# A wait for all issued transfers behind every sixth indirect DMA of a chunk, in four graph layers

### What is the reference?

```python
x = _layernorm(x + _L0_gnn_ref(x, edge_index, edge_weight1, edge_attr_3, edge_attr_5, L0_gnn_W))
x = _layernorm(x + _L1_gnn_ref(x, edge_attr_2, L1_gnn_weight, edge_index))
x = _layernorm(x + _L2_gnn_ref(x, edge_index, edge_attr_2, L2_gnn_g, L2_gnn_mu, L2_gnn_sigma, L2_gnn_root, L2_gnn_bias))
x = _layernorm(x + _L3_gnn_ref(x, edge_weight, edge_attr_3, edge_index, L3_gnn_w1, L3_gnn_b1, L3_gnn_w2, L3_gnn_b2))
# in each layer, with its own message function:
...
src, dst = edge_index[0], edge_index[1]
msg = message(x[src], edge attributes, weights)     # 400000 x 32
out = segment_sum(msg, dst, num_segments=12500)
# layer 1 has source and target the other way round: x[dst] is read, sums go to src
```

### What was edited?

Behind the transfers with t = 5, 11, 17 and 23 of a chunk GpSimd waits until the semaphore of the chunk's buffer has reached the count of all transfers issued so far, and then does one `held(e)`. It is put into the issue loops of all four layers; the other engines' programs are untouched.

```diff
--- before.py
+++ after.py
@@ -1890,6 +1890,14 @@
                 e.indirect_dma_start(
                     blk[j % 6], None, dblk, bass.IndirectOffsetOnAxis(ap=bidx[:, j:j + 1], axis=0)).then_inc(sem(f"bg{j % 6}"), 16)
 
+        FEW = 6
+
+        def few_out(e, name, before, t):
+
+            if t % FEW == FEW - 1 and t < T - 1:
+                e.wait_ge(sem(name), before + 16 * (t + 1))
+                held(e)
+
         def gpsimd_chunk1(e, c, i, k):
             s4 = k % 4
             e.wait_ge(dv.h, v1(c, "adr"))
@@ -1899,6 +1907,7 @@
             for t in range(T):
                 e.indirect_dma_start(
                     pay_d, bass.IndirectOffsetOnAxis(ap=S1.adr[s4][:, t:t + 1], axis=0), S1.pay[s4][:, 33 * t:33 * t + 33], None).then_inc(sem(f"sc{s4}"), 16)
+                few_out(e, f"sc{s4}", (0 if i is None else i * 400) + (416 if k == 4 else 16), t)
 
         def gpsimd_spread(e):
             barrier(e, "gpsimd")
@@ -1938,6 +1947,7 @@
             for t in range(T):
                 e.indirect_dma_start(
                     L3.gb[s][:, t], None, T3_d, bass.IndirectOffsetOnAxis(ap=L3.idx[s][:, t:t + 1], axis=0)).then_inc(sem(f"g3_{s}"), 16)
+                few_out(e, f"g3_{s}", (nth4(i, k) - 1) * 400, t)
 
         def gpsimd_edges3(e):
             e.wait_ge(sem("st_t3"), 64)
@@ -1957,6 +1967,7 @@
                 e.indirect_dma_start(
                     L0.gb[s][:, t * 128:(t + 1) * 128], None, T0_d,
                     bass.IndirectOffsetOnAxis(ap=L0.idx[s][:, t:t + 1], axis=0)).then_inc(sem(f"g_{s}"), 16)
+                few_out(e, f"g_{s}", (nth4(0 if i is None else i, k) - 1) * 400, t)
 
         def gpsimd_edges0(e):
             for s in range(4):
@@ -1979,6 +1990,7 @@
                         e.indirect_dma_start(
                             L2.gb[k][:, t * 96:(t + 1) * 96], None, T2_d,
                             bass.IndirectOffsetOnAxis(ap=L2.idx[k][:, t:t + 1], axis=0)).then_inc(sem(f"g_{k}"), 16)
+                        few_out(e, f"g_{k}", i * 400 + 400 * of0(k), t)
 
         def gpsimd_ends_of(e, layer):
             barrier(e, "gpsimd")
```

### What does the profiler show before the change?

The page is one execution under the profiler, slowest core; times in us unless marked ns, Lnnn a source line. Parts: engine busy times, 40 slices in busy tenths (PEclk is TensorE's granted clock), DMA queues, the critical chain, the costliest instruction groups (busy, mean ns, idle before and its releaser), DMA issues. The chain is left out here.

```text
span 17426.6 us, 139122 instructions
## 1 busy us (share of the span) xinstructions
PE 6259.5 (36%) x33487; PEld 5029.5 (29%) x33487; DVE 12254.2 (70%) x15713; ACT 3280.4 (19%) x5336; POOL 12957.7 (74%) x13715
## 2 busy tenths in 40 slices
PE   1000000000444444444330000000006888888885
PEld 0000000000333333333320000000005777777774
DVE  5666666664899999999663233223227999999996
ACT  0000000000222222222541111111102222222221
POOL 6777777777677777777757777777777777777776
PEclk8555555555777777777665555555558999999997
DMA  4333333331111111111332222222221222222221
GB/s 103 97 96 96 97 97 97 97 97 47 28 28 28 28 28 28 28 28 25 130 130 59 59 58 58 58 59 58 59 53 44 56 54 55 54 53 56 53 56 35
DMA packets 744244, 1076.69 MB, mean 62 GB/s; under 512 B 375703, under 2 KB 508493, under 8 KB 731294
## 3 DMA queue, kind: packets, MB, share of 16 engines
q0 software_dynamic: 417376, 477.82, 11.7%
q1 hardware_dynamic: 250851, 398.14, 8.1%
q10 hardware_dynamic: 75736, 197.70, 3.1%
HBM read 684.92 MB, written 389.48 MB: 62 GB/s over the span
## 5 line engine op out<-in xcount | busy, mean ns | idle before, releaser
L1939 POOL DMA_INDIRECT s_arena<-d_t,s_arena x3125 | 3097.5, 991 | 971.3 <-issue 949.6
L1900 POOL DMA_INDIRECT d_pay<-s_arena x3125 | 3032.2, 970 | 998.1 <-issue 931.7
L1979 POOL DMA_INDIRECT s_arena<-d_t,s_arena x3125 | 2962.2, 948 | 1032.5 <-issue 952.0
L1957 POOL DMA_INDIRECT s_arena<-d_t,s_arena x3125 | 2953.0, 945 | 979.4 <-issue 951.5
L1651 PE MATMUL psall<-s_arena 128*128 128x500 bf16 x1875 | 834.1, 500 | 4373.5 <-DVE psall L881 3584.2
L992 DVE TENSOR_TENSOR s_arena<-s_arena,psall 128x2400 f32<-128x2400 f32 x125 | 332.0, 2656 | 2713.4 <-DMA s_arena<-d_t,s_arena 2713.4
L1758 PE MATMUL psall<-s_w2r,s_arena 128*128 128x384 f32 x4750 | 1728.3, 494 | 16.5 <-DVE s_arena L1091 7.0
L1651 PEld LDWEIGHTS psall<-s_arena 128*128 128x128 bf16 x1875 | 222.1, 118 | 4790.7 <-DVE psall L881 3654.8
L1758 PEld LDWEIGHTS psall<-s_w2r,s_arena 128*128 128x128 f32 x4750 | 1427.6, 315 | 117.8 <-DVE s_agg L1081 48.7
L1840 PE MATMUL psall<-s_tails,s_mfix 128*128 128x32 f32 x6 | 1.9, 411 | 3974.2 <-DVE s_tails L1200 3974.2
L1100 DVE TENSOR_REDUCE s_arena<-s_arena 128x64 f32<-128x1024 f32 x1000 | 1397.4, 1408 | 0.2 <-DVEq L1064 0.2
(11 more groups left out here) (303 smaller groups left out, 17417.3 us busy)
## 6 DMA issues: line engine op xcount, KB each, us to landing
s_arena<-d_t,s_arena POOLq DMA_INDIRECT x9375, 2.5
d_scan<-s_arena ACTq DMA_DIRECT2D x375, 400.0 KB, 2.5
s_arena<-d_ew SPq DMA_DIRECT2D x126, 800.0 KB
s_arena<-d_pay SPq DMA_DIRECT2D x33, 1650.0 KB, 6.8
d_inj<-s_agg SPq DMA_DIRECT2D x125, 400.0 KB, 3.9
s_arena<-d_inj SPq DMA_DIRECT2D x125, 400.0 KB, 3.4
d_pay<-s_arena POOLq DMA_INDIRECT x3125, 2.2
d_fold<-s_arena ACTq DMA_DIRECT2D x33, 1250.0 KB, 4.8
```

Source lines behind the costliest of these rows:

```text
L1900: e.indirect_dma_start(pay_d, bass.IndirectOffsetOnAxis(ap=S1.adr[s4][:, t:t + 1], axis=0), S1.pay[s4][:, 33 * t:33 * t + 33], None).then_ ...
L1939: e.indirect_dma_start(L3.gb[s][:, t], None, T3_d, bass.IndirectOffsetOnAxis(ap=L3.idx[s][:, t:t + 1], axis=0)).then_inc(sem(f"g3_{s}"), 16)
L1957: e.indirect_dma_start(L0.gb[s][:, t * 128:(t + 1) * 128], None, T0_d, bass.IndirectOffsetOnAxis(ap=L0.idx[s][:, t:t + 1], axis=0)).then_i ...
L1979: e.indirect_dma_start(L2.gb[k][:, t * 96:(t + 1) * 96], None, T2_d, bass.IndirectOffsetOnAxis(ap=L2.idx[k][:, t:t + 1], axis=0)).then_inc ...
```

### How long did it take before?

| | us busy in the stretch | share of the stretch |
|---|---|---|
| whole span: GpSimd | 12957.7 | 74% |
| whole span: VectorE | 12254.2 | 70% |
| whole span: TensorE matmul | 6259.5 | 36% |
| layer 0, 300 to 4200 us: GpSimd / VectorE | 2929.72 / 2713.40 | 75% / 70% |
| layer 1, 4400 to 8300 us: GpSimd / VectorE | 2932.97 / 3645.73 | 75% / 93% |
| layer 2, 9000 to 12800 us: GpSimd / VectorE | 2828.47 / 1168.98 | 74% / 31% |
| layer 3, 13200 to 17200 us: GpSimd / VectorE | 3059.58 / 3871.75 | 76% / 97% |

### Faster or slower?

Run time went up by 24.0%.

The changed kernel takes 21,620.78 us (median of 8 runs, 21607.36 to 21629.85) against 17,430.75 us before (8 runs): a ratio of 1.2404, 95% interval 1.239 to 1.2417. That is 4,190 us slower, 2.1 us for each of the 2,000 waits. The direction was as forecast, the size was not: 2,900 us were predicted, and the time lies 720 us above the upper end of the range.

What follows compares the result with a forecast made beforehand. GpSimd's back-to-back indirect transfers (busy plus issue) were taken to bound all four edge layers; 2,000 waits at about 1.45 us add 2,900 us (2,500 to 3,500) to the kernel, predicting 20,350 us, range 19,930 to 20,900.

Steps and rivals of the forecast that it cites:

- The direction: Whole kernel: the added waits make it slower, chance 0.98; faster 0.01, the same 0.01.
- That GpSimd's time is the kernel's time: All four edge layers: GpSimd sets the pace, so time added inside a chunk is on the path, none absorbed.
- That a wait costs 1.45 us: Each of 2,000 waits: next transfer starts about 2.7 us after the last, 1.45 us later than today.
- The first term: End of layer 2: from the last gather's start to the start of VectorE, which waits for it, 2.53 us.
- The second term: GpSimd's own wake-up, taken from its wait for VectorE: 0.28 us, part of it already in the 2.53.
- That all layers cost much the same: Four layers' 2,000 waits: about 1.45 us each; the spread, landing in 2.2 us, may lose 1.25.
- That a drained queue makes issue faster: Rival: 0.30 us issue is a too-full queue; draining saves 3,750 us, giving about 16,600 us; one in a hundred.
- The row that the prediction leaned on for this: Sign against the full-queue rival: after an idle of 2.21 us a transfer takes as long as ever.

### Why the direction was right and the size too small

**The main cause.** 2,000 times GpSimd now stands still until the transfer it issued last has landed, and then needs 0.75 us more to start the next. Each wait costs 2.1 us, 4,190 us in all, because in these layers GpSimd issues transfers back to back and sets the pace. With the same waits at the same places, asking for transfers that had landed already, the kernel took 17,424.56 us against 17,425.03 before: a wait that finds its work done is free, and the standing still is all of it. With waits behind every third transfer instead of every sixth it took 25,440 us, again 2.0 us per wait, so the price is the latency of one landing with the restart behind it, and not the emptying of a queue.

**That GpSimd's time is the kernel's time: right.** The idle time in front of the four layers' transfers grew by 4,147 us and the span by 4,185 us. VectorE, 97% busy in layer 3 before, followed the slower pace and hid nothing.

**That a wait costs 1.45 us: wrong, and this is the step that failed.** The prediction put the next transfer's start 2.7 us after the last one's: 2.53 us until VectorE starts on a landed gather, and about 0.2 us for GpSimd's wake-up, taken from a place where GpSimd waits for VectorE (0.28 us). The first term held: VectorE, waiting for a gather in layer 2 after the change, started 2.52 us after the gather's start, and GpSimd's count, the instruction `held` that carries each new wait, ran 2.4 us after one. The second term was mis-sized: from the count to the next transfer's start GpSimd took 0.75 us behind gathers and 0.78 us behind scatters, not 0.2. In layer 2 the next gather started 3.16 us after the last one, not 2.7. Taken by layers, the undisturbed waits cost 2.08, 1.77, 1.97 and 2.00 us (the last with layer 3's large load cut down), on average 0.5 us more than 1.45: some 1,010 of the 1,290 us missing. Layer 3's load, told below, adds about 240, and the transfers' longer busy time 38. With layer 2's newest transfer left in flight the undisturbed waits fell from 2.27 to about 1.06 us, nearly the 1.25 us of one pitch: landing and restart simply add.

The right size stood in the trace before the change, in rows that the prediction looked past. At the end of layer 0 GpSimd waits once for VectorE and once for an indirect DMA of its own (from that timeline):

```profile
4133.13 0.13 DVE L1205 TENSOR_TENSOR s_frow<-s_frow,psall 128x32 f32<-128x32 f32 x1
4133.53 1.01 POOL L1990 DMA_INDIRECT d_scan<-s_frow,s_fe  x1 [2.15 <-DVE s_frow L1205]
4136.51 1.03 POOL L2002 DMA_INDIRECT s_agg<-d_scan,s_endi  x1 [1.97 <-DMA d_scan<-s_frow,s_fe]
```

Behind VectorE the transfer starts 0.27 us after the end (4133.26 to 4133.53). Behind its own store GpSimd stands idle for 1.97 us, against 2.01 us (938.1 / 466) in layer 1 after the change, where the transfers are scatters too. 2.0 us of idle time instead of 0.3 for the scatters, and some 0.3 us more for the gathers (landing 2.4 to 2.5 us instead of 2.2), would have given 500 x 1.7 + 1,500 x 2.0 = 3,850 us.

The difference is not that one wait is for VectorE and the other for a DMA. At the end of layer 1 GpSimd's next transfer waits for VectorE's L1212 (timeline from 8937 to 8943 us):

```profile
8936.85 2.73 DVE L1212 MEMSET s_agg<- 125x3200 f32 x1 [5.39 <-ACTq L159]
8940.46 1.13 POOL L1996 DMA_INDIRECT s_agg<-d_fold,s_endb  x1 [22.77 <-DVE s_arena L1215]
```

L1212 ends at 8939.58 and the transfer starts 0.88 us later. (The row names L1215, the last instruction of VectorE before; the kernel waits for L1212.) What goes with the length is where the wait stands. At 4133.53 the transfer carries its wait itself. At 4136.51 and 8940.46 an instruction of GpSimd's queue ahead of it carries the wait, and in the changed kernel the count does. In the view of line 2002 for 4134 to 4136.6 us it is the first of two register moves, which runs as soon as the store has landed, 0.8 us ahead of the transfer:

```profile
L2002 POOLq MOVE  x2: 29/34/38, 4135.7 to 4136.3; - x2
```

So the prediction took its 0.28 us from a wait of the other form. No run put one wait in both forms, so that the form is the cause is a reading of these rows and not tried.

The Trainium skill, "DMA: Bandwidth & Descriptors", section "Anatomy of one DMA — SWDGE (gpsimd) path", puts a fixed cost of about 2.0 us on a DMA that GpSimd issues, most of it the confirmation that the last byte is in memory. The trace agrees in kind: a landing took 2.2 to 2.5 us here (medians by layer), within 0.1 us the same behind three transfers as behind six. The Trainium skill, "Perfetto Trace Analysis", section "DMA Instruction — SWDGE (GPSIMD)", says that such an instruction ends in the profile when its descriptors are written, not when the data are there. The trace agrees: the bars are 0.95 us long, and the landing comes 1.5 us later.

**That all layers cost much the same: wrong for layer 3.** Its waits cost 2.48 us each, some 250 us more in all than layer 2's. Once per chunk a wait took about 4.4 us instead of 2.1, a few microseconds behind an 800 KB load of edge weights that SyncE issues. With that load cut to 50 KB (4 partitions filled instead of 64), layer 3's waits cost 2.00 us, as layer 2's did with 2.01, and the whole kernel was about 220 us faster. Before the change GpSimd stood still for no single gather in the middle of a chunk, so a late one could pass unnoticed there; that is argued and was not tried. A sign of it stood in the trace before, right behind the store at 12994.08 that the prediction read its wake-up from:

```profile
12992.73 0.50 SPq L2113 DMA_DIRECT2D s_arena<-d_ew  x1
...
13003.46 1.03 POOL L2002 DMA_INDIRECT s_agg<-d_scan,s_endi  x1 [8.37 <-DMA d_scan<-s_frow,s_fe]
```

L2113 is that load, issued 1.35 us ahead of the store and 1.2 us behind another of its kind, and GpSimd then stood idle for 8.37 us until the store had landed, where the same wait at the end of layer 0 took 1.97 us. The Trainium skill, "DMA: Bandwidth & Descriptors", section "Queues, rings and completion order", says that every DMA engine takes turns among the queues that have work for it, one packet at a time. The run fits that, with a gather some 2.3 us late beside the load, but shows no single packets.

**That a drained queue makes issue faster: rightly given one chance in a hundred.** Between waits the transfers start 1.25 us apart as before, with 0.30 us of idle time, with batches of six and of three. So the pitch does not come from a full queue. The row that the prediction leaned on for this, a busy time of 1.01 us after an idle of 2.21, is of a transfer of another kind than the gathers of 0.94 us, so it does not show this; the batches do.

### What carries over to other kernels?

Price a wait by one of the same form somewhere else in the trace. Here a transfer that carried its wait itself started 0.27 us behind VectorE, and one whose wait stood on an instruction ahead of it 0.77 to 0.88 us after what it waited for, whether that was a DMA or VectorE; GpSimd behind its own DMA stood idle 2.0 us in all. On an engine that issues back to back, a wait for its newest transfer costs landing and restart each time. A wait for transfers several pitches old costs nothing (17,424.56 against 17,425.03 us), and leaving just one in flight took the undisturbed waits from 2.27 to about 1.06 us. Once somebody waits for single transfers, large loads on other queues begin to matter.

### What did the runs show of the hardware that was not expected?

- GpSimd started its next indirect DMA 3.16 us after the start of the one it waited for, where VectorE started 2.52 us after the start of a gather of the same kind. GpSimd's count behind the wait ran as early as VectorE; 0.75 us of the 3.16 lie between that count and the next transfer.
- A wait on a semaphore that has its count already, and the count behind it, cost GpSimd no measurable time between running transfers: some 2,000 of them changed the kernel by -0.5 us.
- One 800 KB load issued a few microseconds earlier by another engine delayed the landing of a gather by about 2.3 us (4.43 against 2.15 us of idle time).
